# Attention: a head's negated maxima taken and transposed in one place, inside the first unit of the next head

## The edit

The transpose of a head's negated maxima moves from behind the second maximum (`b` is 1) of the next head's first unit to right behind the negation, which stands behind the first maximum (`b` is 0). The last head's pair, behind the loop, stays as it was.

```diff
                         if head and u == 0:
                             if b == 0:
                                 negate_max(head - 1)
-                            else:
                                 turn_max(head - 1)
             negate_max(HEADS - 1)
             turn_max(HEADS - 1)
```

## The computation

```python
def _L0_attn_a_ref(x, Wk, Wq, Wv, Wu, bu):      # x: (1, 2048, 128), 16 heads of 8
    keys = x @ jnp.triu(Wk).T
    queries = x @ jnp.tril(Wq).T
    values = x @ Wv.T
    ...
    dot = jnp.einsum('bqhs,bkhs->bhqk', queries, keys) * scale
    att = jax.nn.softmax(dot, axis=-1)
    out = jnp.einsum('bhqk,bkhs->bqhs', att, values).reshape(b, t, e)
    return out @ Wu.T + bu

x = x + _L0_attn_a_ref(_layernorm(x, axis=-1), ...)
x = x + _L0_ffn_ref(...)
... # six more blocks
```

## The kernel as it stood

| | us |
|---|---|
| time, median of 3 runs (lowest, highest) | 1628.84 (1627.59, 1629.21) |
| the profiled execution's own time | 1628.38 |
| its span | 1626.7 |
| VectorE busy in the span | 1360.6 (84%) |
| TensorE busy in the span | 1485.5 (91%) |
| ScalarE busy in the span | 936.1 (58%) |
| L874, 512 reductions of 128x1024 | 585.1, 1213 ns each |
| L860, 16 negations | 67.1 to 624.4 (first and last start), 174 ns each |
| L867, 16 transposes | 68.3 to 624.7 (first and last start), 199 ns each |

### Profiler output for the unedited kernel

The page is one execution under the profiler, slowest core; times in us unless marked ns, Lnnn a source line. Parts: engine busy times, 40 slices in busy tenths (PEclk is TensorE's granted clock), DMA queues, the critical chain, the costliest instruction groups (busy, mean ns, idle before and its releaser), DMA issues. The chain is left out here.

```text
span 1626.7 us, 27667 instructions
## 1 busy us (share of the span) xinstructions
PE 1485.5 (91%) x10314; PEld 771.6 (47%) x10314; DVE 1360.6 (84%) x2455; ACT 936.1 (58%) x1751; POOL 295.8 (18%) x352
## 2 busy tenths in 40 slices
PE   7999999999999999799997898877999869989698
PEld 2122222222222222488862333324888748869587
DVE  7999999999999997476747999997767658787686
ACT  3189999999999999532236666653322332222232
POOL 4200000000000000000016878872000200020000
PEclk8599999999999999899999999999999979999799
DMA  3341100000000011000002222120000002300123
GB/s 108 118 141 31 34 31 25 25 25 25 25 24 25 32 42 33 1 1 1 1 1 72 73 66 69 66 71 4 1 1 1 1 19 88 106 1 1 53 84 101
DMA packets 41329, 66.15 MB, mean 41 GB/s; under 512 B 11444, under 2 KB 18661, under 8 KB 40490
## 3 DMA queue, kind: packets, MB, share of 16 engines
q1 hardware_dynamic: 41194, 64.37, 12.9%
HBM read 56.68 MB, written 6.75 MB: 39 GB/s over the span
## 5 line engine op out<-in xcount | busy, mean ns | idle before, releaser
L874 DVE TENSOR_REDUCE row_max<-ps 128x1 f32<-128x1024 f32 x512 | 585.1, 1213 | 16.5 <-PE ps L659 16.2
L780 ACT ACTIVATE probs<-ps 128x512 f32<-128x512 f32 x944 | 505.6, 596 | 57.1 <-PE ps L674 40.6
L659 PE MATMUL ps<-k_stack,q_stack 48*128 48x512 bf16 x1024 | 323.7, 402 | 8.4 <-DMA k_stack<-parts 2.7
L600 PE MATMUL ps<-probs,v_head 128*16 128x256 f32 (+1 forms) x3800 | 313.5, 402 | 6.3 <-issue 6.3
L674 PE MATMUL ps<-q_stack,k_stack 51*128 51x512 bf16 x944 | 286.9, 385 | 3.4 <-DMA q_stack<-max_dram 2.7
L1400 PE MATMUL ps<-s_hc,ident 128*128 128x512 f32 x256 | 139.0, 628 | 47.9 <-DVE s_hc L1673 42.8
L1053 ACT ACTIVATE x_gate<-ps 128x512 f32<-128x512 f32 x128 | 76.4, 598 | 184.5 <-PE ps L122 184.4
L659 PEld LDWEIGHTS ps<-k_stack,q_stack 48*128 48x128 bf16 x1024 | 60.1, 95 | 253.7 <-DVE row_max L874 234.6
L1325 POOL TENSOR_TENSOR s_dbx<-s_dx,s_b_rows 128x512 f32<-128x512 f32 x128 | 159.4, 1271 | 35.2 <-DVE s_h L1664 34.7
L1664 DVE TENSOR_TENSOR_SCAN s_h<-ps,s_state,s_dbx 128x512 f32<-128x512 f32 x128 | 156.8, 1266 | 4.5 <-POOL s_dbx L1325 2.8
L600 PEld LDWEIGHTS ps<-probs,v_head 128*16 128x16 f32 x3800 | 62.6, 94 | 201.5 <-issue 100.8
(11 more groups left out here) (346 smaller groups left out, 1953.6 us busy)
## 6 DMA issues: line engine op xcount, KB each, us to landing
s_b_rows<-s_b_dram SPq DMA_DIRECT2D x64, 256.0 KB, 3.2
y_spread<-y_probs_dram SPq DMA_DIRECT2D x128, 128.0 KB, 3.0
q_stack<-q_parts_dram SPq DMA_DIRECT2D x30, 96.0 KB
k_stack<-k_parts_dram SPq DMA_DIRECT2D x30, 96.0 KB
w_w<-w_dram SPq DMA_DIRECT2D x1, 2048.0 KB, 8.3
q_stack<-q_parts_dram SPq DMA_DIRECT2D x30, 64.0 KB
k_stack<-k_parts_dram SPq DMA_DIRECT2D x30, 64.0 KB
o_dram<-o_sb SPq DMA_DIRECT2D x60, 32.0 KB
```

The source lines that it names most:

```text
L600: last = nc.tensor.matmul(core.ps[32 * c:32 * c + VROWS, O_BANK, cut], v_head[buf][:, kt, :], probs[:, m % RING, c * CH:(c + 1) * CH][:, cut],
L659: last = nc.tensor.matmul(core.ps[:, 2 * b + r, :], qst[buf][0:KROWS, u * P:(u + 1) * P], kst[buf][0:KROWS, key:key + CH], start=True, sto ...
L780: nc.scalar.activation(probs[:, us % RING, c * CH:(c + 1) * CH], core.ps[:, S_BANK + n % S_RING, :], ACT.Exp).then_inc(exp_done, 1)
L874: nc.vector.tensor_reduce(mx[:, head % 2, u, b:b + 1], core.ps[:, 2 * b:2 * b + 2, :], mybir.AxisListType.XY, ALU.max).then_inc(max_done, 1)
```

## Forecast, written ahead of the run

VectorE was taken to bound the first stage, attention over sixteen heads; 2.4 us lost against 2.2 us and perhaps 0.6 us back summed to -0.4 us, hence 1628.4 us, range 1625.4 to 1631.2 us.

## Measured

Run time stayed within half a per cent, down by 0.14%.

| | before | after |
|---|---|---|
| median of 22 runs, us | 1628.82 | 1626.61 |
| lowest to highest, us | 1626.45 to 1630.8 | 1623.07 to 1628.19 |
| span of the profiled execution, us | 1626.7 | 1621.4 |
| its own time, us | 1628.38 | 1623.07 |

The ratio is 0.9986, with a 95% interval of 0.9979 to 0.9992: the kernel became 2.2 us faster, under 0.2%, but clear of zero. The profiled execution of after is the fastest of its 22, so its span shows too much. The stretch that the change touches is read better from the first negation to the last: 67.11 to 624.44 us before (557.33 us), 66.53 to 622.13 us after (555.60 us), which is 1.73 us less. The other 3.6 us of the difference between the spans lie ahead of the first negation (0.58 us) and behind the last (3.0 us); the medians do not confirm them.

What follows compares the result with a forecast made beforehand.

Steps and rivals of the forecast that it cites:

- The price: At fifteen head boundaries: negation and transpose cost VectorE 0.38 us instead of 0.22 us, 0.16 us more, 2.4 us lost.
- the gain of early arrival: At late attention heads: maxima reach the score matmuls 0.97 us sooner, some 0.95 + 0.95 + 0.3 = 2.2 us back.
- the idle times a few reductions later: In the attention stage: perhaps 0.6 us more back, because ScalarE then falls less behind.
- The strongest way to the other side: The wait stops VectorE 0.4 us a head, late DMAs land no sooner: 6 us lost, 1634.8 us; slower had 0.13.

## Afterwards

### Why the prediction was right, and one term of it was too small

The forecast was 1628.4 us in a range of 1625.4 to 1631.2, with "the same" as the likeliest case (0.74). The kernel took 1626.61 us against 1628.82 us, a ratio of 0.9986 (0.9979 to 0.9992). So the forecast of -0.4 us, "nothing that can be measured", was short: the 2.2 us are small but clear of zero. (The forecast also read VectorE as busy 9 tenths or more only up to the thirteenth slice; the row has nines up to the fifteenth. Nothing hangs on that.)

**The main cause.** The negated maxima of a head leave for the second pass 1.0 us sooner, and that ends a wait at the few heads where they had come too late. There VectorE, the engine that sets the pace of this stage, stood idle (TensorE's waits for them were 1.5, 1.6 and 0.5 us at the second, third and tenth head before; after, none is left between 60 and 620 us). Over the stretch from the first to the last negation (557.33 us before, 555.60 us after) that is worth 1.73 + 15 x 0.13 = 3.7 us, and the wait of the transpose for the negation costs 15 x 0.13 = 1.95 us of it. With the parts held back on GpSimd by 1.1 us and VectorE's program of the changed kernel, the long heads came back and the kernel took 1631.38 us, 1.0019 of before. With the early transpose but without the wait (on another head's maxima) it took 1623.4 us, 0.997 of before.

**Why just these heads were late.** Their store of the maxima to DRAM was slow: 4.38, 4.46, 3.21 and 3.03 us to the issue of the load behind it at the second, third, tenth and fourteenth head, against 2.75 us at a quiet one. Each time a packet of the kind that the profile calls instruction was on the DMA engines during the store. At the second and third head, which make 3.05 of the 3.7 us, the last four of the store's 256 packets started only when that packet ended (111.50 and 149.96 us, against 111.50 and 149.97 us). Leaving 1 us sooner, the stores of the changed kernel were through before it came. That was a gift of where these packets fell, and not a part of the forecast.

**The price was forecast at 0.16 us a boundary and measured 0.13 us.** The transpose, behind the negation at once, has to wait for it. The forecast took the 0.18 us of the negation, added 0.08 us for the semaphore as between VectorE and GpSimd, and 0.12 us for the transpose. In the trace of after the transpose starts 0.21 us after the negation (364.23 to 364.44), so the handover inside one engine takes about 0.04 us (0.21 - 0.17) and not 0.08 us; the next reduction starts 0.13 us later. With one more unit of lag, where nothing is late in either order, the changed order costs 1.76 us over the stretch, against the 2.4 us of the forecast.

The Trainium skill, "VectorE: DVE Perf Modes", section "The DRAIN you can't avoid", says that an instruction which reads what the one ahead of it on VectorE wrote needs a semaphore or one instruction in between. No run here leaves the semaphore out. What the traces show is the price: with a reduction in between, as before, nothing is waited for, and with the semaphore alone a head gets 0.13 us longer.

**The step that was sized too small is the gain of early arrival: 2.2 us, and perhaps 0.6 us more, against 3.7 us.** That it exists and where it lies was read rightly from the gaps of VectorE and the waits for the DMA. The forecast gave each of the two latest heads 0.95 us, about the 0.97 us by which the transpose moves, and 0.3 us to a third; it took the DMAs behind them as equally long at every head. From the second negation to the third it took 38.32 us before and 36.99 us after, which with the price of 0.13 us makes 1.46 us won; the next interval won 38.54 - 37.08 + 0.13 = 1.59 us, the 10th 0.52 us, the 14th 0.09 us. Two things made it more. The store of the maxima took 4.38 and 4.46 us at the two longest heads before, and 2.76 and 2.75 us after; that delay of 1.6 to 1.7 us came off together with the 1 us. As an estimate, with stores as slow as before the two heads could have won no more than 2 x 0.97 = 1.9 us, where they won 3.05 us. And the idle times a few reductions later, which the forecast held for possible at 0.6 us, did shrink, from 0.65 and 0.69 us to 0.38 and 0.47 us.

**The strongest way to the other side** was that the wait stops VectorE for 0.4 us a head and the DMAs land no sooner: 6 us slower. It fell with the 0.13 us, and with the 36.99 us of the formerly long second head. The half of it that says "no sooner" was tried on its own: with the parts held back the kernel was slower than before by a ratio of 1.0019. The 1634.8 us of this case lay outside the range of 1625.4 to 1631.2 us, though slower had a chance of 0.13.

### What to carry to other kernels

Two dependent instructions on a busy engine cost the wait between them only when nothing stands in between: a long independent instruction between producer and consumer hides it, but also makes the result that much later, so look where the result goes before closing the gap. A result with a round trip ahead of it (here DRAM and back) can be late at a few heads only, and a median hides these: list the distance of one marker from head to head, and price the change in quiet and in long heads separately. If one marker's lateness is all that a reordering cures, more lag or an earlier departure elsewhere may cure it without the reordering's price: with one unit more lag the order of before took 0.9988 of the kernel before, and the change 0.9986, so neither is clearly the better. And when one round of a loop is slower than the rest, look at the packets of its transfers before taking their time as fixed: here the long heads were those whose store shared the DMA engines with an instruction packet.

### What the runs showed of the hardware that was not expected

The store of the maxima (four DMAs of 3 KB, 256 packets) took 2.74 to 2.78 us from its first issue to the issue of the load behind it in 96 of the 128 heads of all eight traces, and 2.82 to 4.64 us in the other 32. In each of these 32 an instruction packet (8 or 16 KB) was on the DMA engines between the issue and the last packet of the store. Among the 96 this was so in six, and there it was over within 0.56 us of the issue, ahead of the store's first packet (0.81 us or more behind the issue). The seven stores over 4 us all met a 16 KB one. Six of them are the second and third head of three kernels: the kernel before, the one with both instructions behind the second maximum, and the one with the parts 1 us later. In these six the last four packets of the store started within 0.02 us of the end of the instruction packet. The seventh (4.33 us) is at the last head but one, with more lag and the changed order, and that head's interval did not grow.

At the second head the 16 KB packet started at 109.95 to 110.47 us in all six kernels with a lag of 20 units, wherever the store stood. A store whose four bursts had ended by then took 2.76 to 2.78 us. The traces show the two together, to within 0.02 us; no run moved the instruction packet alone, and why four packets had to wait for it is not shown: in the kernel with the parts 1 us later, 252 packets had ended 0.15 us ahead of it, and the last four still came behind it. Nor is the rest of the delay: the load of the head at 146 us was issued about 1.1 us behind the store's last packet, against 0.4 us in the kernel after.

The windows of the kernel before around the slow store show little traffic on the DMA engines as a mean; this is the busiest:

```profile
148.00:150.00 2.00, 2.00 (x26) 0.40 (x24) 2.00 (x3) 1.89 (x5) 0.00 (x0) 1.00 0.07 12
```

Its last two columns are the mean busy share of the DMA engines and GB/s; the 2 us on either side have 0.03 and 0.02. The Trainium skill, "DMA: Bandwidth & Descriptors", section "Latency and other measured facts", has the latency of HBM rise from 0.2 us on average to 2 us at high load. The trace of this core does not point there: its own traffic was not high, and one packet on an engine, which such a mean hides, stood where the store stopped.
